# A graph network on one core: attention batches written out instead of looped, an aligned table, and weight products spread over the batches

### What does this kernel compute?

```python
def _L0_gnn_ref(x, W, a, edge_index):
    rows, cols = edge_index[:, 0], edge_index[:, 1]
    h = jnp.einsum('nd,hdo->hno', x, W)
    s1 = jnp.einsum('hno,ho->hn', h, a1)
    s2 = jnp.einsum('hno,ho->hn', h, a2)
    e = jax.nn.leaky_relu(s1[:, rows] + s2[:, cols], negative_slope=0.2)
    ex = jnp.exp(e - seg_max[:, rows])
    alpha = ex / seg_sum[:, rows]
    msg = alpha[:, :, None] * h[:, cols]
    return relu(segment_sum(msg, rows))   # the heads side by side

def _L1_gnn_ref(x, edge_index, W0, W1):
    for k in range(5):
        agg = jax.ops.segment_sum(x[row] * norm, col, num_segments=n)
        x = x @ W0[k].T + agg @ W1[k].T
    return x

h = relu(layernorm(x)); x = x + _L0_gnn_ref(h, L0_gnn_W, L0_gnn_a, edge_index_t)
h = relu(layernorm(x)); x = x + _L1_gnn_ref(h, edge_index, L1_gnn_W0, L1_gnn_W1)
```

### Which lines change?

All 28 batches are written out on VectorE, TensorE and ScalarE, with constant indices. `base` is moved up to a border of 16 words inside its tensor (13 words of padding). In batches of 32 the links of the weights' chain stand at steps 8, 10, 13, 16, 23 and no longer at 17, 19, 22, 25, 29. The 20 products of the layers' weights no longer stand ahead of the batches: batches 1 to 20 hold one each, its two halves on TensorE behind steps 26 and 30, into a PSUM bank of its own, and ScalarE copies it out, where VectorE did; the loads of the matrices are issued between those of the masks.

```diff
@@ -63,7 +63,9 @@
 
-PHASES = {32: (17, 19, 22, 25, 29), 16: (3, 5, 8, 10, 14), 8: (0, 1, 3, 5, 6)}
+PHASES = {32: (8, 10, 13, 16, 23), 16: (3, 5, 8, 10, 14), 8: (0, 1, 3, 5, 6)}
+
+PRODUCT = (26, 30)
 
@@ -143,6 +145,7 @@
     loc_u = tmp(STEPS)
+    tmp(-at[0] % BODY)
     base = tmp(STEPS).bitcast(I32)
@@ -168,7 +171,7 @@
     psum = nc.alloc_psum_tensor("psum", [P, 2 * BANKS, 512], F32)
-    carries_ps, p_ps = psum[:, BANKS + 1, :], psum[:, BANKS + 2, :]
+    carries_ps, p_ps, product_ps = psum[:, BANKS + 1, :], psum[:, BANKS + 2, :], psum[:, BANKS + 3, :]
     scores_ps = psum[:, BANKS, 0:2 * P].rearrange("p (v e) -> p v e", v=2)
@@ -214,6 +217,12 @@
 
+
+    product_of = {count + 1: (k, j, count) for k, j, count in horner_steps()}
+
+    def first_of_level(c):
+        return product_of[c][1] == LAYERS - product_of[c][0]
+
     def step_tiles(engine, body):
@@ -299,15 +308,16 @@
             sp.wait_ge(proj_ready, NT + 2)
-            made = 0
-            for k in range(LAYERS - 1, -1, -1):
-                sp.wait_ge(horner_ps, made) if made else None
-                sp.dma_start(wA[:, :, 0:D], w0[k].rearrange("(c p) f -> p c f", p=P)).then_inc(hw_in, 16)
-                sp.dma_start(wB[:], w1[k].rearrange("(c p) f -> p c f", p=P)).then_inc(hw_in, 16)
-                made += LAYERS - k + 1
-            for c in range(2, len(BATCHES)):
-                sp.wait_ge(gap_ready, c - 1)
-                load_masks(c)
+            for c in range(1, len(BATCHES)):
+                if c > 1:
+                    sp.wait_ge(gap_ready, c - 1)
+                    load_masks(c)
+                if c in product_of and first_of_level(c):
+                    k, _, count = product_of[c]
+                    if count > 1:
+                        sp.wait_ge(horner_ps, count - 1)
+                    sp.dma_start(wA[:, :, 0:D], w0[k].rearrange("(c p) f -> p c f", p=P)).then_inc(hw_in, 16)
+                    sp.dma_start(wB[:], w1[k].rearrange("(c p) f -> p c f", p=P)).then_inc(hw_in, 16)
 
@@ -430,14 +440,14 @@
             place_weights(0, 0, HALF)
-            with act.Fori(0, PAIRED) as i:
-                for h in range(2):
-                    weight_rows(2 * i + h, h * HALF, HALF)
-                    place_weights(2 * i + h + 1, (1 - h) * HALF, HALF)
-            for c in range(2 * PAIRED, len(BATCHES)):
+            for c in range(len(BATCHES)):
                 weight_rows(c, slots(c), BATCHES[c][0])
...
                     place_weights(c + 1, slots(c + 1), BATCHES[c + 1][0])
+                if c in product_of:
+                    _, j, count = product_of[c]
+                    act.wait_ge(horner_ps, count)
+                    act.activation(horner[:, j, :, :], product_ps.rearrange("p (m f) -> p m f", m=2), ACT.Copy).then_inc(horner_copied, 1)
 
@@ -622,10 +632,6 @@
 
-            for k, j, count in horner_steps():
-                dve.wait_ge(horner_ps, count)
-                nc.vector.tensor_copy(horner[:, j, :, :], agg[:, count % BANKS, :].rearrange("p (m f) -> p m f", m=2)).then_inc(horner_copied, 1)
-
             rev = slice(None, None, -1)
@@ -639,8 +645,7 @@
             def place_scores(c, at, size, b, rows_in):
-                dve.wait_ge(att_landed[landing(c) if isinstance(c, int) else b], rows_in)
-                dve.nop(nofuse=True)
+                dve.wait_ge(att_landed[landing(c)], rows_in)
                 nc.vector.tensor_copy(side_by_side[:, :, 0:HEADS * size].rearrange("p v (k h) -> p k v h", h=HEADS),
@@ -689,7 +694,7 @@
                 after(c, 13)
-                if not isinstance(c, int) or c > 0:
+                if c > 0:
                     dve.wait_ge(p_ready, c)
@@ -713,7 +718,7 @@
                 weight_last(c, q0, at, 1)
-                node = dve.value_load(last_node[0:1, bass.ds(c, 1)], min_val=0, max_val=N)
+                node = dve.value_load(last_node[0:1, c:c + 1], min_val=0, max_val=N)
                 dve.wait_ge(p_turned, c + 1)
@@ -722,13 +727,13 @@
                     _, nodes = nc.values_load_multi_w_load_instructions(
-                        base[0:1, bass.ds(q0 + part, count)], engines=(mybir.EngineType.DVE,), min_val=0, max_val=N,
+                        base[0:1, q0 + part:q0 + part + count], engines=(mybir.EngineType.DVE,), min_val=0, max_val=N,
                         skip_runtime_bounds_check_because="a node, held at N when the steps are laid out")
...
                         q = q0 + s
-                        if not isinstance(q, int) or q + AHEAD < STEPS:
+                        if q + AHEAD < STEPS:
                             dve.wait_ge(step_summed, q + AHEAD + 1)
-                            make_narrow((s + AHEAD) % BANKS, bass.ds(q + AHEAD, 1))
+                            make_narrow((s + AHEAD) % BANKS, slice(q + AHEAD, q + AHEAD + 1))
                         dve.wait_ge(step_summed, q + 1 + CREDIT)
@@ -738,7 +743,7 @@
                             z, a, b, w, _ = PHASES[size]
-                            side = 1 - c % 2 if isinstance(c, int) else 1 - at // HALF
+                            side = 1 - c % 2
                             if s == z:
@@ -758,10 +763,7 @@
                 make_narrow(t, slice(t, t + 1))
-            with dve.Fori(0, PAIRED) as i:
-                batch(2 * i, i * SLOTS, 0, HALF, (HALF, HALF, (i + 1) * 32, (i + 1) * (16 * HALF)))
-                batch(2 * i + 1, i * SLOTS + HALF, HALF, HALF, (0, HALF, (i + 2) * 32, (i + 2) * (16 * HALF)))
-            for c in range(2 * PAIRED, len(BATCHES)):
+            for c in range(len(BATCHES)):
                 size, q0, _ = BATCHES[c]
@@ -926,29 +928,29 @@
 
-            begun = 0
-            for k, j, count in horner_steps():
-                if j == LAYERS - k:
-                    pe.wait_ge(hw_in, 32 * (LAYERS - k))
-                    begun = count - 1
-                pe.wait_ge(horner_copied, max(begun, count - BANKS)) if begun else None
-                for m in range(2):
-                    into = agg[:, count % BANKS, m * D:(m + 1) * D]
-                    if k == LAYERS - 1:
-                        for c in range(2):
-                            last = nc.tensor.transpose(into[:, c * P:(c + 1) * P], (wA, wB)[j][:, c, m * P:(m + 1) * P], ident[:])
-                        continue
+            def half_product(c, m):
+                k, j, count = product_of[c]
+                if m == 0:
+                    if first_of_level(c):
+                        pe.wait_ge(hw_in, 32 * (LAYERS - k))
+                    if count > 1:
+                        pe.wait_ge(horner_copied, count - 1)
+                into = product_ps[:, m * D:(m + 1) * D]
+                if k == LAYERS - 1:
+                    for c in range(2):
+                        last = nc.tensor.transpose(into[:, c * P:(c + 1) * P], (wA, wB)[j][:, c, m * P:(m + 1) * P], ident[:])
+                else:
                     terms = [(wA, j)] * (j < LAYERS - k) + [(wB, j - 1)] * (j > 0)
...
                                                     start=(t == 0 and c == 0), stop=(t == len(terms) - 1 and c == 1))
-                last.then_inc(horner_ps, 1)
-
+                if m == 1:
+                    last.then_inc(horner_ps, 1)
 
...
                 pe.wait_ge(scores_placed, c + 1)
-                if not isinstance(c, int) or c > 0:
+                if c > 0:
                     pe.wait_ge(gap_ready, c)
@@ -993,7 +995,7 @@
                         size2 = more
-                        b = 1 - c % 2 if isinstance(c, int) else 1 - at // HALF
+                        b = 1 - c % 2
                         for phase, behind in enumerate(PHASES[size]):
@@ -1003,15 +1005,14 @@
                                 turn_weights(c + 1, size2)
+                    if c in product_of and s in PRODUCT:
+                        half_product(c, PRODUCT.index(s))
 
...
             turn_weights(0, HALF)
-            with pe.Fori(0, PAIRED) as i:
-                batch(2 * i, i * SLOTS, i * (SLOTS // GROUP), 0, HALF, HALF)
-                batch(2 * i + 1, i * SLOTS + HALF, i * (SLOTS // GROUP) + HALF // GROUP, HALF, HALF, HALF)
-            for c in range(2 * PAIRED, len(BATCHES)):
+            for c in range(len(BATCHES)):
                 size, q0, _ = BATCHES[c]
```

### Where does the old version spend its time?

How to read it: one execution, slowest core, us unless ns; L and a number is a source line. 1 busy time by engine, 2 the same in 40 slices (tenths; PEclk the granted TensorE clock), 3 DMA queues, 4 the chain that set the end, 5 groups by cost and what they waited for, 6 DMA issues and landing times.

```text
span 6863.8 us, 107565 instructions
## 1 busy us (share of the span) xinstructions
PE 5179.2 (75%) x24157; PEld 4132.9 (60%) x24157; DVE 5111.0 (74%) x11948; ACT 823.6 (12%) x3000; POOL 4818.5 (70%) x5076
## 2 busy tenths in 40 slices
PE   4776666657888887777777777777888887777777
PEld 3666556646666665666665666665666665555555
DVE  5477777787888887777776777777777777777777
ACT  1345555530000000000000000000000000000000
POOL 1576666526777777777777777777777777777776
PEclk8788888869999999999999999999999999999999
DMA  4333333314333333333333333334333333333333
GB/s 127 93 103 99 103 102 100 91 46 145 111 112 111 112 111 103 110 110 110 110 110 102 109 110 110 110 110 140 111 111 110 111 111 103 110 110 110 110 110 102
DMA packets 326620, 741.70 MB, mean 108 GB/s; under 512 B 87305, under 2 KB 166590, under 8 KB 326462
## 3 DMA queue, kind: packets, MB, share of 16 engines
q0 software_dynamic: 239616, 658.04, 33.9%
q1 hardware_dynamic: 86846, 82.19, 3.6%
HBM read 686.94 MB, written 52.95 MB: 108 GB/s over the span
## 4 chain that ended last, share of the span: by engine, by line
POOL 34%; issue 23%; PE 21%; DVE 12%; DVEq 6%; DMA 3%; ACT 0%; another core or an unknown queue 0%; POOLq 0%; SPq 0%; ACTq 0%
POOL RING L388 34%; PE psum L1064 13%; PE psum L991 4%; DMA RING<-y_table,gidx 3%; DVE onehot L700 2%; DVEq L724 2%; DVE BOTH L835 2%; DVE BOTH L735 2%; DVE RING L835 1%; PE psum L1075 1%; DVE onehot L703 1%; DVEq L219 1%; PE psum L944 1%; DVEq L835 1%; PE psum L924 1%
## 5 line engine op out<-in xcount | busy, mean ns | idle before, releaser
L388 POOL DMA_INDIRECT RING<-y_table,gidx x4160 | 3965.6, 953 | 1383.0 <-issue 1213.0
L1064 PE MATMUL psum<-RING,onehot 128*128 128x256 f32 x16640 | 3952.5, 388 | 1138.5 <-DVE onehot L700 529.8
L1064 PEld LDWEIGHTS psum<-RING,onehot 128*128 128x128 f32 x16640 | 3050.8, 190 | 2031.9 <-DVE onehot L700 1557.7
L835 DVE TENSOR_TENSOR BOTH<-BOTH,psum 128x512 f32 x2496 | 1708.4, 684 | 556.4 <-PE psum L1064 552.7
L700 DVE TENSOR_SCALAR onehot<-iota_free,loc 128x256 f32<-128x256 f32 x4162 | 1529.0, 367 | 297.2 <-PE psum L1064 181.9
L835 DVE TENSOR_TENSOR RING<-RING,psum 128x512 f32 x1664 | 1138.8, 684 | 381.8 <-PE psum L1064 380.2
L371 POOL DMA_INDIRECT RING<-att_table,gidx x832 | 801.3, 963 | 519.2 <-issue 232.7
L991 PE MATMUL psum<-onehot,RING 128*87 128x128 f32 x4992 | 761.0, 313 | 364.3 <-DVE onehot L703 282.0
L991 PEld LDWEIGHTS psum<-onehot,RING 128*87 128x87 f32 x4992 | 668.7, 181 | 435.7 <-DVE onehot L703 329.8
L428 ACT ACTIVATE RING<-RING 128x64 f32<-128x64 f32 x2496 | 598.7, 333 | 1.9
L735 DVE TENSOR_TENSOR BOTH<-BOTH,psum 87x384 f32 x832 | 456.8, 549 | 83.5 <-PE psum L991 79.6
(11 more groups left out here) (171 smaller groups left out, 1264.9 us busy)
## 6 DMA issues: line engine op xcount, KB each, us to landing
RING<-y_table,gidx POOLq DMA_INDIRECT x4160
y_table<-ybuf SPq DMA_DIRECT2D x245, 128.0 KB, 1.9
RING<-att_table,gidx POOLq DMA_INDIRECT x832, 2.8
res_table<-RING SPq DMA_DIRECT2D x1, 6272.0 KB, 24.5
BOTH<-res_table SPq DMA_DIRECT2D x1, 6272.0 KB, 27.3
out<-BOTH SPq DMA_DIRECT2D x48, 128.0 KB
BOTH<-mask_table SPq DMA_DIRECT2D x25, 192.0 KB
RING<-in_x SPq DMA_DIRECT2D x1, 4224.0 KB, 14.5
```

The lines of the kernel that those rows point to most:

```text
L388: pool.indirect_dma_start(rows[:, t % BODY, :], None, table, bass.IndirectOffsetOnAxis(ap=gidx[:, t:t + 1], axis=0)).then_inc(rows_landed[ ...
L835: return nc.vector.tensor_tensor(t, t, agg[:, b, :].rearrange("p (w f) -> p w f", w=2), ALU.add)
L1064: last = nc.tensor.matmul(agg[:, s, w * D:(w + 1) * D], onehot[:, s, w * P:(w + 1) * P], rows[:, h * GROUP + s, 0:D], start=True, stop=True)
```

### How fast was the old version?

| | before |
|---|---|
| median of 3 runs | 6860.43 us (6850.49 to 6861.69) |
| the profiled execution | 6865.82 us, span 6863.8 us |
| PE busy | 5179.2 us (75%) |
| VectorE (DVE) busy | 5111.0 us (74%) |
| GpSimd (POOL) busy | 4818.5 us (70%) |
| ScalarE (ACT) busy | 823.6 us (12%) |
| gathers of the attention, L371 | 832, 801.3 us busy |
| gathers of the layers, L388 | 4160, 3965.6 us busy |

### Did it help?

New time over old: 0.9784, so faster.

The changed kernel takes 6708.88 us (median of 4 runs, 6707.03 to 6713.92), the kernel before 6859.81 us beside it: a ratio of 0.9784 (95% interval 0.9772 to 0.9796), 151 us less. The profiled execution has a span of 6705.2 us, which is 158.6 us less than the 6863.8 us of before.

A forecast was written before the change was run, and what follows sets the result against it. Two loops share the attention, GpSimd's gathers waiting for VectorE's and TensorE's steps. Terms 133 + 47 + 30 - 40 = 170 us, capped at 165 us, less 30 us lost between loops: 6860 - 135 = 6725 us, range 6690 to 6785 us.

The forecast's parts named there:

- What bounds the attention: Attention stage: two loops share it; GpSimd's 832 gathers waited 153.1 us for ring slots, on VectorE's and TensorE's steps.
- The border: Step-base loads on VectorE's chain: 3.61 us each off a 64-byte border, 1.10 us on it; 53 x 2.51 = 133 us freed.
- The start: Start of attention: weight products held first scores until 230 us; without them steps start at about 183 us, some 47 us earlier.
- The loop: The loop's way back: about 2.9 us of issue per round, 12 rounds, 30 us saved by writing out.
- The products' cost: Products spread over twenty batches: an estimated 57 us of TensorE time, with ScalarE's copy; 40 us taken as exposed.
- The cap: GpSimd's 153 us of waiting plus some 12 us of tail: at most 165 us; 30 us off for loops hindering each other.
- The early chain: Attention batches: with scores wanted from step 8, VectorE will at times wait for a landing; part of the 30 us loss.
- The other side: Fetching written-out code of three engines stalls them 6 us a batch, ending near 6880 us; slower was given 0.04.

### Why was the prediction right?

The forecast was 135 us less, in a range of 75 to 170 us less; measured were 151 us less (6859.81 to 6708.88 us). That two loops share the stage, and that GpSimd caps what can be won, was right. Several sizes were not, and the closeness of the number is in part luck: errors of 20 us one way and of 30 and 11 us the other way stand in it. Step by step:

**What bounds the attention.** The prediction said that two loops share this stage, VectorE's with TensorE's and GpSimd's gathers, and that the second waited for the first. That was so: GpSimd had 832 gathers of 0.95 us, a gap of 0.30 us between any two, and longer gaps in which it waited for steps. The profile lists 153.1 us in 67 gaps under TensorE; less 0.30 us for each, 133 us were waiting. After the change no gap is above 0.31 us, and the busy time is the same 801 us. The main cause of the outcome is that these 133 us are gone: the last gather starts 132 us earlier. The largest single part is the table's border. Put into the kernel before by itself, it leaves 31 us of waiting, all in one wait at the start, which the spread products then take away. The parts overlap, as all of the change but the border takes 98 us of the waiting away as well.

**The border.** It said that a load of 16 step bases takes 3.61 us because the table is off a 64-byte border, and would take 1.10 us, as the aligned table of the layers does. So it was: with one line of padding added to the kernel before, and all else as it was, the loads took 1.10 us and the kernel 6738.5 us, 118 us less. Two of the 53 loads are of 8 registers, which makes it 131 us of loads and not 133. Taken out of the changed kernel again, the same line costs 50 us (6758.6 us), because there the rest of the change has left VectorE room. That 64 bytes are the unit is not shown; only this border was tried.

**The start.** It said that the steps would begin some 47 us earlier without the products of the layers' weights ahead of them. The first addition moved from 247.1 to 199.0 us, 48 us. With the products put back ahead in the changed kernel the time rose by 39 us, to 6747.6 us. It is less than 48 because GpSimd only stalled once its 64 slots were full: one wait of 30 us. In the changed kernel, in turn, VectorE waits 25.7 us at once for rows that have not landed yet.

**The loop.** It counted 30 us of issue on the loop's way back. Its own working, 12 rounds of 2.9 us, would give 35 us; the profile lists 11 such waits, 30.3 us together. Written out and nothing else, the kernel before became 66 us faster (6791.3 us): next to those 30 us, 33 us of issue ahead of the rescaling of the batch's first node went as well, which the prediction had not counted. The load of that node takes 0.32 us in the looped form and 0.31 us in the other, so it is not the load; what in the looped form held the engine there stays open. In the changed kernel this part is hidden: border, written-out batches and early chain together, with the products still ahead, took 6747.6 us, 9 us more than the border alone. The last gather starts at the same time within 2 us (1227.5 and 1229.5 us), and the tail behind it is 70 us where it is 63 us: 53 steps are still to be added there, and 47 with the border alone. Why VectorE is further behind stays open.

**The products' cost.** It put their time on TensorE at 57 us, of which 40 us would be exposed between the steps. The first is about right (54 us busy), the second was wrong: with 188 of their 224 matmuls left out the time was 6711.3 us, against 6708.9 us with all of them, and with all of them in the batches, ScalarE's copies too, GpSimd never waits. TensorE's time between the steps is spare once GpSimd is the cap.

**The cap.** It put the most that can be won at 153 us of GpSimd's waiting and 12 us of the tail, and took 30 us for what the two loops would lose to each other, a size for which it had no row. The cap is what makes the sum come out: the terms alone give 170 us by the prediction, and with what was measured (131 + 48 + 63, no cost for the products) 242 us. Any sum above the cap would have given the same forecast, so the wrong terms for the loop and the products did no harm. All three sizes in the cap were off. The waiting was 133 us and not 153, as the 67 gaps hold 20 us that no change to the steps can take away. Nothing of it was lost, where 30 us were allowed for. And the tail gave 22.6 us and not 12: its loads were counted, but not that fewer steps would be left, 53 where it was 64, once GpSimd no longer runs a whole ring ahead. With 132 and 22.6 us in their places the 135 us become 154.6 us, which is what the stage lost in the profiled executions; the medians differ by 151 us.

**The early chain.** It expected waits for landings from asking for the scores at step 8. They came, 84 us on VectorE, and cost nothing: with the links back at steps 17 to 29 the kernel took 6708.3 us, and VectorE waited 93 us for rows. So the early links are neither the reason for these waits nor worth anything here.

**The other side.** It named the fetching of written-out code, at 6 us a batch, as the way to be slower. The two queues of instructions, before and then after (packets, MB, share of 16 engines), show 1.46 MB and 1.95 MB:

```profile
q14 instruction: 137, 1.12, 0.1%
q8 instruction: 21, 0.34, 0.0%
```

```profile
q8 instruction: 61, 1.00, 0.1%
q14 instruction: 116, 0.95, 0.0%
```

Half a megabyte more, and no wait that it could be charged with: VectorE's issue during the attention fell from 243 us to 34 us. The Trainium skill, "Runtime: NRT & Kernel Launch", section "Instruction fetch mechanics", states that a long kernel is streamed by prefetch with its cost mostly hidden, and that a taken branch out of the prefetched window makes the engine wait for its target. The trace agrees with both so far as it goes: the way back of the loop showed about 2.9 us of issue, and the straight code has no wait in its place. That these 2.9 us are such a fetch no run shows.

### What carries over to other kernels?

When two loops of engines feed each other, add up the gains of the slower one, but stop at the waiting of the other: here parts worth 118 us and 98 us alone gave 151 us together, and once the border was right, the written-out batches and the early chain brought nothing by themselves, though the spread products need the batches written out. Count as waiting only what is above the gap that the engine leaves anyway: 50 gaps of 0.30 us looked like 15 us still to be won, and there was nothing. Look at the sequencer's own loads: putting a table that is loaded 16 registers at a time on a 64-byte border took 2.51 us off each load, and the same kind of load elsewhere in the same trace (1.10 us beside 3.61 us) showed the price before anything was run. Work that stands ahead of a stage is best put where an engine that isn't the cap has time: there 188 matmuls weighed nothing.

### What did the runs show of the hardware?

A TENSOR_LOAD of 16 registers from SBUF took 3.61 us with its first word three words past a 64-byte border, counted from the start of its tensor, and 1.10 us on the border, with the address from a register or constant. A load of 8 took 1.85 to 1.89 us off the border and 0.59 us on it; one of those 8 begins in the middle of a 64-byte stretch (16 x 51 + 8 words into the aligned table) and took the same 0.598 us, so what counts may be a smaller unit than 64 bytes. The runs don't separate that: only offsets of three and eleven words were timed against none and against eight. GpSimd's indirect gathers of 128 rows took 0.95 us each with a gap of 0.30 us between them, and no kernel here went below these 1.25 us a step. The Trainium skill, "DMA: Bandwidth & Descriptors", section "Latency and other measured facts", gives about 600 ns as the floor of a tensor_load. Here the trace disagrees for one register: the load of a single node took 0.31 us.
